# Mixing matrices fetched by index with a gathering DMA per group, in place of a halving of candidates

## The chip, the cores and the metric

One core of a Trainium2 chip runs the program once per launch. The metric is the device time of one execution in microseconds (us); lower is better. The kernel before is given by the median of three timed runs.

## The reference, cut to what matters

```python
# x: (32, 32, 512) f32; itok: (32,) integers 0 to 15; cond_weights: (16, 32, 32)
y = einsum('bct,bcd->bdt', x, cond_weights[itok])      # one 32x32 mixing matrix per batch

def W(w, base):                                       # for w1, w2 and w3, each with its mean
    d = w - base
    return base + mean(abs(d)) * sign(d)              # the mean is over the whole matrix

h = silu(y @ W1.T) * (y @ W3.T)                       # 1024 tokens, 512 -> 1792
out = x + h @ W2.T                                    # 1792 -> 512
```

## The kernel before, in words

There are 1024 tokens of 512 values. 128 of them are a **group** (8 groups, `GROUPS`; `HG` is 4, half of them). A group is four batches of 32 channels, so on the partitions its mix is a 128x128 block-diagonal matrix with four 32x32 blocks, `mix_diag[:, g, :]`. Four TensorE (PE) matmuls per group, with x as the weights and `mix_diag` moving, give y transposed into bank g of PSUM (L357). GpSimd (POOL) zeroes `mix_diag` at the start (L345).

Precision: each f32 operand is split into a high part (rounded to the fast f32 form, a copy on ScalarE, ACT) and a low part (the difference, on VectorE, DVE). A product is high x high, high x low and low x high: three matmuls. `y_group(g)` exists on both engines: ACT copies PSUM to `y_high` (L616), DVE subtracts to `y_low` (L868). `y_copy(g)` (ACT, L626) keeps two groups of full y in SBUF (`y_full`), which also frees their banks.

**How before chooses the mixing matrices.** For every partition all 16 candidates (`choices`, 16 x 32 values) are loaded by one 256 KB DMA (L276). `split_itok` (DVE) takes the index apart into four bits. ACT copies the lower eight candidates for each group of a half (L756), and `pick_mix(half)` (DVE) halves the candidates four times with a predicated copy (L1061: 128x1024, 512, 256 and 128 elements). Then DVE and ACT copy the blocks into `mix_diag` (even ones L1069, odd ones L748), for four groups at once. All this is done twice, for groups 0 to 3 and 4 to 7. Until then PE does 26 warm-up matmuls (`WARM_UP`, L351).

**The stage behind it.** SP loads, in this order, the indices, `choices`, x (two pieces of 1 MB), and then w1 and its mean m1 in nine chunks (the last three are smaller), m1's piece ahead of w1's (L285, L286). PE's order is written out by hand: the eight mixes; `early_base(0)` (24 matmuls of 512 columns on the mean weights of the first 128 rows of w1); `early_sign(0)` (16 on the signs of the difference); `early_base(1)`; `early_sign(1)`, with `mean(gate)` between its two halves, a tiny matmul that adds up the |w1 - m1| sums of all partitions and so needs the last chunk of w1; then `first_pair` (48, with the finished weights), `classic(2, 0)` (12), `first_step(3)`, whose first part is `p1(3)`, and the steps of a one-level Strassen scheme for pairs 3 to 13, then the second product (L544 to L546) to the end.

`early_base(0)` waits for `early_low(0)` (DVE), which waits for `early_high(0)` (ACT, L636), which before waits for both pieces of chunk 0. DVE's list behind the mixes: `y_low` for groups, `early_low`, per chunk `w1_absorb(c)` (w1 - m1, L882, the last two chunks also the sum of magnitudes, L886), with `t_add(0)` (L904) after chunk 4; `absorb(0)` (L927, the first staged difference of w3), `coefficient(gate)` (L934, waits for `mean`), then `first_full`, `first_low`, `early_gate(0)`, `full(2)` and so on to `plain_low(3)` (L982), for which `p1(3)` waits. Each engine works its list strictly in order.

```python
            for g in range(GROUPS):
                pe.wait_ge(even_placed, (g // HG + 1) * PER_GROUP // 2)
                pe.wait_ge(odd_placed, (g // HG + 1) * PER_GROUP // 2)
                pe.wait_ge(x_loaded[g // HG], 16)
```

## Time and profile before

| | |
|---|---|
| median of 3 runs | 244.0 us (243.93 to 244.13) |
| the profiled execution | 243.93 us, span 242.2 us, 1.73 us around it |
| PE busy | 237.7 us (98%) |
| DVE / ACT / POOL busy | 177.3 / 135.7 / 1.2 us |
| chain that ended last | PE 92%, DVE 3%, ACT 3%, DMA 1% |
| DMA | 36.11 MB, mean 149 GB/s |

The span runs from the first to the last instruction of the execution. "L351" is a line of the kernel. An entry of a timeline or of the chain is: start, length, engine, what; in brackets the idle time before it and what ended it. The chain of waits is followed back from the last instruction. "PEclk" is the share of full clock that TensorE was granted. An instruction of the f32 warm-ups or mixes shows as two matmul records.

### The profile page before, as it was taken

The page shows a single profiled execution, that of the slowest core. Times are in us where ns is not written, and L with a number is a line of the kernel's source. Part 1 is how long each engine was busy: PE and PEld are TensorE (multiplying, and loading weights), DVE is VectorE, ACT ScalarE, POOL GpSimd, SP SyncE. Part 2 cuts the span into 40 slices and gives each one's busy share as a digit, 9 for nine tenths or more (in the row PEclk, how much of TensorE's full clock was granted, in tenths as well). Part 3 has the DMA queues.
Part 4 walks back from the last instruction along what each step waited for, and adds up shares of the span by engine and source line. Part 5 has one row for each costly group of instructions (what it writes and reads, how often), then busy time and mean ns, then how long its engine had stood idle before and what let it go on. Part 6 is the DMA issues. An engine that isn't in the chain of part 4 may idle for free.

```text
span 242.2 us, 2926 instructions
## 1 busy us (share of the span) xinstructions
PE 237.7 (98%) x1096; PEld 198.6 (82%) x1096; DVE 177.3 (73%) x214; ACT 135.7 (56%) x188; POOL 1.2 (0%) x5
## 2 busy tenths in 40 slices
PE   8999999999999999999999999999999999999994
PEld 8988888888888788888888888888888888888883
DVE  3989969989889789799999995796863452523053
ACT  5199978698999969985565641541423131322000
POOL 1000000000000000000000000000000000000000
PEclk9999999999999999999999999999999999999999
DMA  6999900467279846636522202020220660000044
GB/s 188 407 410 407 352 16 5 173 190 263 84 279 348 330 165 200 206 121 246 168 97 87 88 0 89 8 78 0 87 89 0 195 239 3 0 0 0 0 176 173
DMA packets 12190, 36.11 MB, mean 149 GB/s; under 512 B 1296, under 2 KB 1808, under 8 KB 12176
## 3 DMA queue, kind: packets, MB, share of 16 engines
q1 hardware_dynamic: 12176, 35.92, 42.2%
q8 instruction: 9, 0.15, 0.3%
q14 instruction: 5, 0.04, 0.1%
HBM read 33.82 MB, written 2.10 MB: 148 GB/s over the span
## 4 chain that ended last, share of the span: by engine, by line
PE 92%; DVE 3%; ACT 3%; DMA 1%; issue 0%; SPq 0%; DVEq 0%
PE psum L450 15%; PE psum L454 14%; PE psum L452 14%; PE psum L545 10%; PE psum L546 10%; PE psum L544 10%; PE psum L383 3%; PE psum L385 3%; PE psum L384 3%; DVE scratch L1061 2%; PE psum L410 2%; PE psum L430 2%; PE psum L411 2%; PE psum L431 2%; PE psum L432 2%; ACT y_high L616 1%
## 5 line engine op out<-in xcount | busy, mean ns | idle before, releaser
L544 PE MATMUL psum<-w_high,y_high 128*128 128x512 f32 x112 | 43.6, 389 | 0.0
L545 PE MATMUL psum<-w_low,y_high 128*128 128x512 f32 x112 | 43.6, 389 | 0.0
L546 PE MATMUL psum<-w_high,y_low 128*128 128x512 f32 x112 | 43.6, 389 | 0.0
L1030 DVE TENSOR_TENSOR y_low<-hidden,y_high 128x1024 fp32r<-128x1024 f32 x14 | 17.0, 1223 | 25.5 <-ACT y_high L740 25.3
L450 PE MATMUL psum<-y_high,w_high 128*128 128x512 f32 x88 | 34.4, 391 | 0.0
L740 ACT CAST y_high<-hidden 128x1024 fp32r<-128x1024 f32 x14 | 14.7, 1055 | 35.0 <-PE psum L546 35.0
L452 PE MATMUL psum<-y_low,w_high 128*128 128x512 f32 x88 | 34.3, 390 | 0.0
L454 PE MATMUL psum<-y_high,w_low 128*128 128x512 f32 x88 | 34.2, 389 | 0.0
L450 PE MATMUL psum<-y_high,plain_w_high 128*128 128x512 f32 x66 | 25.8, 391 | 0.0
L454 PE MATMUL psum<-y_high,plain_w_low 128*128 128x512 f32 x66 | 25.7, 389 | 0.0
L452 PE MATMUL psum<-y_low,plain_w_high 128*128 128x512 f32 x66 | 25.7, 389 | 0.0
L957 DVE SCALAR_TENSOR_TENSOR ring<-sign,coeff,ring 128x1024 f32<-128x1024 fp8e4 x19 | 24.3, 1279 | 0.5 <-ACT sign L657 0.5
L544 PEld LDWEIGHTS psum<-w_high,y_high 128*128 128x128 f32 x112 | 21.0, 188 | 4.4
L545 PEld LDWEIGHTS psum<-w_low,y_high 128*128 128x128 f32 x112 | 21.0, 188 | 4.4
L546 PEld LDWEIGHTS psum<-w_high,y_low 128*128 128x128 f32 x112 | 21.0, 188 | 4.3
L450 PEld LDWEIGHTS psum<-y_high,w_high 128*128 128x128 f32 x88 | 16.5, 188 | 3.5
L454 PEld LDWEIGHTS psum<-y_high,w_low 128*128 128x128 f32 x88 | 16.5, 188 | 3.5
L452 PEld LDWEIGHTS psum<-y_low,w_high 128*128 128x128 f32 x88 | 16.5, 188 | 3.3
L987 DVE TENSOR_TENSOR w_low<-scratch,w_high 128x1024 fp32r<-128x1024 f32 x11 | 13.4, 1222 | 4.0 <-ACT w_high L700 4.0
L1176 DVE TENSOR_TENSOR scratch<-psum,scratch 128x512 f32<-128x512 f32 x8 | 5.4, 692 | 13.5 <-PE psum L546 13.5
L692 ACT CAST w_high<-ring 128x1024 fp32r<-128x1024 f32 x8 | 8.4, 1052 | 11.8 <-DVE ring L957 11.8
L450 PEld LDWEIGHTS psum<-y_high,plain_w_high 128*128 128x128 f32 x66 | 12.4, 188 | 2.8 <-DVE hidden L1004 0.3
(99 smaller groups left out, 412.0 us busy)
## 6 DMA issues: line engine op xcount, KB each, us to landing
ring<-in_m SPq DMA_DIRECT2D x34, 512.0 KB, 4.6
ring<-in_w SPq DMA_DIRECT2D x9, 512.0 KB, 3.8
hidden<-in_w SPq DMA_DIRECT2D x6, 512.0 KB, 13.3
scratch<-in_w SPq DMA_DIRECT2D x5, 512.0 KB, 3.7
hidden<-in_x SPq DMA_DIRECT2D x2, 1024.0 KB, 7.0
scratch<-in_x SPq DMA_DIRECT2D x1, 2048.0 KB, 9.8
out<-scratch SPq DMA_DIRECT2D x8, 256.0 KB, 2.0
hidden<-in_cond_w SPq DMA_DIRECT2D x1, 256.0 KB, 2.8
```

The source lines that it names most:

```text
L383: nc.tensor.matmul(dst, w_high[:, w_set, n], y_high[:, b, :], start=(k == 0), stop=False)
L450: nc.tensor.matmul(dst, high[:, n], y_high[:, b + k, :], start=start and k == 0, stop=False, skip_group_check=True)
L452: nc.tensor.matmul(dst, high[:, n], y_low[:, b + k, :], start=False, stop=False, skip_group_check=True)
L454: last = nc.tensor.matmul(dst, low[:, n], y_high[:, b + k, :], start=False, stop=(k == 1), skip_group_check=True)
L544: nc.tensor.matmul(dst, h_high, w_high[:, w_set, m], start=start, stop=False)
L545: nc.tensor.matmul(dst, h_high, w_low[:, w_set, m], start=False, stop=False)
L546: return nc.tensor.matmul(dst, h_low, w_high[:, w_set, m], start=False, stop=stop)
L692: nc.scalar.copy(plain_parts(HIGH, q), slot(q)[:, 0:n]).then_inc(plain_high_ready, 1)
L740: nc.scalar.copy(h_part(y_high, u), hidden_of(u).rearrange("p (h t) -> p h t", h=2))\
L957: nc.vector.scalar_tensor_tensor(out=slot(q), in0=sign_of(q), scalar=coeff[:, phase:phase + 1], in1=slot(q), op0=ALU.mult, op1=ALU.add).th ...
L987: nc.vector.tensor_tensor(w_low[:, q % 2, :], comb, w_high[:, q % 2, :].bitcast(F32), ALU.subtract)\
L1030: nc.vector.tensor_tensor(h_part(y_low, u), hidden_of(u).rearrange("p (h t) -> p h t", h=2), h_part(y_high, u).bitcast(F32), ALU.subtract)\
```

## The change

What it does:

- **Indices to rows.** POOL makes `first_row` (16 x partition) with an iota, DVE adds the index (one integer add). `cond_w` in DRAM is seen as 2048 rows of 32 values, and POOL issues eight indirect DMAs, one per group, each fetching one row of 128 B for each of 128 partitions.
- **Placing.** `place(g)` (DVE): one predicated copy of 128x128 elements writes the fetched 32 columns where the partition's own batch block lies (`own_batch`, made by five small memsets on POOL). `split_itok`, `pick_mix`, ACT's copies, the copies into blocks, and the load of `choices` are gone.
- **Orders and waits.** PE waits for the mix of each group by itself; x comes in four pieces; 16 warm-ups in place of 26. `early_high` waits for the first piece of m1 alone (`m1_first_in`). `early_base` sums its parts on `y_high` first and its `y_low` part last. `mean(gate)` comes ahead of both halves of `early_sign(1)`. ACT and DVE have new orders of their early lists; `y_low` of groups 0 to 3 is taken from `y_full` in SBUF; `t_add(0)` follows the last chunk, and `absorb(0)` / `signs(0)` follow `full(2)` / `plain_high(2)`.

```diff
-    WARM_UP = 26
+    WARM_UP = 16
...
+        own_batch = sb("own_batch", [P, PER_GROUP], I32)
+        first_row = sb("first_row", [P, GROUPS], I32)
+        row = sb("row", [P, GROUPS], I32)
+        fetched = sb("fetched", [P, GROUPS, C], F32)
...
-        choices = hidden[:, at:at + CANDIDATES * C].rearrange("p (s d) -> p s d", s=CANDIDATES)
...
-        LEFT = CANDIDATES // 2 * HG * C
-        left = [scratch[:, half * LEFT:(half + 1) * LEFT]
-                .rearrange("p (s g d) -> p s g d", s=CANDIDATES // 2, g=HG) for half in range(2)]
...
-        x_loaded = [sem(f"x_loaded{i}") for i in range(2)]
+        x_loaded = [sem(f"x_loaded{i}") for i in range(4)]
+        m1_first_in = sem("m1_first_in")
...
             sp.dma_start(itok[:], cond).then_inc(itok_in, 16)
-            sp.dma_start(choices, cond_w).then_inc(choices_in, 16)
             x_dram = x.rearrange("(g b) c t -> (b c) g t", g=GROUPS)
-            for i in range(2):
-                g = slice(i * HG, (i + 1) * HG)
+            for i in range(4):
+                g = slice(2 * i, 2 * i + 2)
                 sp.dma_start(x_in[:, g, :], x_dram[:, g, :]).then_inc(x_loaded[i], 16)
...
-                sp.dma_start(ring[:, s], m1_flat[:, s]).then_inc(w1_in[c], 16)
+                sp.dma_start(ring[:, s], m1_flat[:, s]).then_inc(m1_first_in if c == 0 else w1_in[c], 16)
                 sp.dma_start(w1_diff[:, s], w1_flat[:, s]).then_inc(w1_in[c], 16)
...
         def _(pool):
+            nc.gpsimd.iota(first_row[:], pattern=[[0, GROUPS]], base=0, channel_multiplier=CANDIDATES)\
+              .then_inc(first_row_ready, 1)
             nc.gpsimd.memset(mix_diag, 0.0).then_inc(diag_zeroed, 1)
+            nc.gpsimd.memset(own_batch[:], 0).then_inc(own_zeroed, 1)
+            pool.wait_ge(diag_zeroed, 1)
+            pool.wait_ge(own_zeroed, 1)
+            for b in range(PER_GROUP):
+                nc.gpsimd.memset(own_batch[b * C:(b + 1) * C, b:b + 1], 1).then_inc(own_ready, 1)
+            pool.wait_ge(own_ready, PER_GROUP)
+            pool.wait_ge(row_ready, 1)
+            matrices = cond_w.rearrange("p s d -> (p s) d")
+            for g in range(GROUPS):
+                nc.gpsimd.indirect_dma_start(fetched[:, g, :], None, matrices,
+                                             bass.IndirectOffsetOnAxis(ap=row[:, g:g + 1], axis=0))\
+                  .then_inc(mix_fetched[g], 16)
...
-                pe.wait_ge(even_placed, (g // HG + 1) * PER_GROUP // 2)
-                pe.wait_ge(odd_placed, (g // HG + 1) * PER_GROUP // 2)
-                pe.wait_ge(x_loaded[g // HG], 16)
+                pe.wait_ge(mix_placed, g + 1)
+                pe.wait_ge(x_loaded[g // 2], 16)
...
             def early_base(u):
+
                 pe.wait_ge(early_low_ready, u + 1)
                 for half in range(2):
+                    pe.wait_ge(y_high_ready, (half + 1) * HG)
+                    pe.wait_ge(y_copied, 1 if u == 0 else 3)
+                    dst = psum[:, BASE_BANKS[u] + half, :]
+                    for k in range(KT):
+                        n = slice(u * UNIT + k * P, u * UNIT + (k + 1) * P)
+                        b = half * KT + k
+                        nc.tensor.matmul(dst, w_high[:, 0, n], y_high[:, b, :], start=(k == 0), stop=False)
+                        nc.tensor.matmul(dst, w_low[:, 0, n], y_high[:, b, :], start=False, stop=False)
                     pe.wait_ge(y_low_ready, (half + 1) * HG)
-                    pe.wait_ge(y_copied, 1 if u == 0 else 3)
-                    whole(psum[:, BASE_BANKS[u] + half, :], 0, u * UNIT, half).then_inc(early_base_summed, 1)
+                    for k in range(KT):
+                        n = slice(u * UNIT + k * P, u * UNIT + (k + 1) * P)
+                        last = nc.tensor.matmul(dst, w_high[:, 0, n], y_low[:, half * KT + k, :], start=False,
+                                                stop=(k == KT - 1))
+                    last.then_inc(early_base_summed, 1)
...
+                        if half == 0:
+                            mean(gate, CHUNKS)
                         pe.wait_ge(early_base_read, half + 1)
-                        if half == 1:
-                            mean(gate, CHUNKS)
...
             def y_copy(g):
 
-                act.wait_ge(y_low_ready, g + 2)
+                if g < HG:
+                    act.wait_ge(y_summed, g + 2)
+                else:
+                    act.wait_ge(y_low_ready, g + 2)
...
             def early_high(u):
-                act.wait_ge(w1_in[0], 32)
+                act.wait_ge(m1_first_in, 16)
...
-            def odd_blocks(half):
-                groups = slice(half * HG, (half + 1) * HG)
-                act.wait_ge(mix_chosen, (half + 1) * BITS)
-                for b in range(1, PER_GROUP, 2):
-                    s = slice(b * C, (b + 1) * C)
-                    nc.scalar.copy(mix_diag[s, groups, s], left[half][s, 0, :, :]).then_inc(odd_placed, 1)
...
-            act.wait_ge(choices_in, 16)
-            for half in range(2):
-                n = CANDIDATES // 2
-                nc.scalar.copy(left[half], choices[:, 0:n, :].unsqueeze(2).to_broadcast([P, n, HG, C]))\
-                  .then_inc(left_copied, 1)
-            act.wait_ge(diag_zeroed, 1)
-            for half in range(2):
-                odd_blocks(half)
-
-            for g in range(HG):
+            y_group(0)
+            y_group(1)
+            y_copy(0)
+            early_high(0)
+            y_group(2)
+            y_group(3)
+            y_copy(2)
+            for g in range(HG, GROUPS):
                 y_group(g)
-            early_high(0)
-            y_group(4)
-            y_group(5)
-            y_copy(0)
-            y_group(6)
-            y_group(7)
             early_high(1)
-            y_copy(2)
+            y_copy(4)
+            y_copy(6)
             early_signs(0)
             w1_abs(0)
             early_signs(1)
             w1_abs(1)
-            y_copy(4)
-            y_copy(6)
             early_read(0)
             for c in range(2, ACT_SUMS):
                 w1_abs(c)
+            w1_signs(1)
             early_read(1)
-            w1_signs(1)
-
-
-            signs(0)
+
...
             plain_high(2)
+            signs(0)
             t_high(0, T1)
...
             def y_group(g):
-                dve.wait_ge(y_high_ready, g + 1)
                 half, t = g // HG, slice(g % HG * P, (g % HG + 1) * P)
-                nc.vector.tensor_tensor(y_low[:, half * KT:(half + 1) * KT, t],
-                                        psum[:, g, :].rearrange("p (k n) -> p k n", k=KT),
+                if half == 0:
+                    dve.wait_ge(y_copied, g // 2 + 1)
+                    full_y = y_full[:, half * KT:(half + 1) * KT, t]
+                else:
+                    dve.wait_ge(y_high_ready, g + 1)
+                    full_y = psum[:, g, :].rearrange("p (k n) -> p k n", k=KT)
+                nc.vector.tensor_tensor(y_low[:, half * KT:(half + 1) * KT, t], full_y,
...
-                dve.wait_ge(w1_in[c], 32)
+                dve.wait_ge(w1_in[c], 16 if c == 0 else 32)
+                if c == 0:
+                    dve.wait_ge(m1_first_in, 16)
...
-            def pick_mix(half):
-                groups = slice(half * HG, (half + 1) * HG)
-                dve.wait_ge(left_copied, half + 1)
-                for i in range(BITS):
-                    n = CANDIDATES >> (i + 1)
-                    if i == 0:
-                        upper = choices[:, n:2 * n, :].unsqueeze(2).to_broadcast([P, n, HG, C])
-                    else:
-                        dve.wait_ge(mix_chosen, half * BITS + i)
-                        upper = left[half][:, n:2 * n, :, :]
-                    nc.vector.copy_predicated(
-                        left[half][:, 0:n, :, :],
-                        bit[:, i, groups].unsqueeze(1).unsqueeze(3).to_broadcast([P, n, HG, C]),
-                        upper).then_inc(mix_chosen, 1)
-
-                dve.wait_ge(mix_chosen, (half + 1) * BITS)
-                for b in range(0, PER_GROUP, 2):
-                    s = slice(b * C, (b + 1) * C)
-                    nc.vector.tensor_copy(mix_diag[s, groups, s], left[half][s, 0, :, :])\
-                      .then_inc(even_placed, 1)
+            def place(g):
+
+                dve.wait_ge(mix_fetched[g], 16)
+                nc.vector.copy_predicated(
+                    mix_diag[:, g, :].rearrange("p (b d) -> p b d", b=PER_GROUP),
+                    own_batch[:].unsqueeze(2).to_broadcast([P, PER_GROUP, C]),
+                    fetched[:, g, :].unsqueeze(1).to_broadcast([P, PER_GROUP, C])).then_inc(mix_placed, 1)
...
             nc.vector.memset(mean_of[:], 1.0 / COUNT).then_inc(const_ready, 1)
-            split_itok()
-            dve.wait_ge(bits_ready, 2 * BITS - 1)
+            dve.wait_ge(itok_in, 16)
+            dve.wait_ge(first_row_ready, 1)
+            nc.vector.tensor_tensor(row[:], itok[:], first_row[:], ALU.add).then_inc(row_ready, 1)
             dve.wait_ge(diag_zeroed, 1)
-            for half in range(2):
-                pick_mix(half)
-
-            for g in range(HG):
-                y_group(g)
+            dve.wait_ge(own_ready, PER_GROUP)
+            for g in range(5):
+                place(g)
+            y_group(0)
+            place(5)
+            y_group(1)
             early_low(0)
-            for g in range(HG, GROUPS):
+            place(6)
+            y_group(2)
+            place(7)
+            for g in range(3, GROUPS):
                 y_group(g)
             for c in range(CHUNKS):
                 w1_absorb(c)
                 if c == 0:
                     early_low(1)
-                if c == 4:
-                    t_add(0)
-
-
-            absorb(0)
+
+            t_add(0)
+
             coefficient(gate, CHUNKS)
             first_full(slice(0, QUAD))
...
             full(2)
+            absorb(0)
             t_add(1)
             early_gate(1)
```

DVE's list at the start of the program, after the constant for the warm-ups. Before (`scratch` holds the candidates that are left):

```order
L1061 COPY_PREDICATED scratch<-bit,hidden 128x1024 [waits left_copied]
L1061 COPY_PREDICATED scratch<-bit,scratch 128x512 [waits mix_chosen]
L1061 COPY_PREDICATED scratch<-bit,scratch 128x256 [waits mix_chosen]
L1061 COPY_PREDICATED scratch<-bit,scratch 128x128 [waits mix_chosen]
L1069 COPY hidden<-scratch 32x4x32 [waits mix_chosen]
L868 TENSOR_TENSOR y_low<-psum,y_high 128x4x128 [waits y_high_ready] x4
L876 TENSOR_TENSOR w_low<-ring,w_high 128x512 [waits early_high_ready]
```

Now, on the same engine, from the placing of group 4 on (`hidden` holds `mix_diag`):

```order
L1052 COPY_PREDICATED hidden<-own_batch,fetched 128x128 [waits mix_fetched4]
L882 TENSOR_TENSOR y_low<-scratch,y_high 128x4x128 [waits y_copied]
L1052 COPY_PREDICATED hidden<-own_batch,fetched 128x128 [waits mix_fetched5]
L882 TENSOR_TENSOR y_low<-scratch,y_high 128x4x128 [waits y_copied]
L889 TENSOR_TENSOR w_low<-ring,w_high 128x512 [waits early_high_ready]
L1052 COPY_PREDICATED hidden<-own_batch,fetched 128x128 [waits mix_fetched6]
L882 TENSOR_TENSOR y_low<-scratch,y_high 128x4x128 [waits y_copied]
L1052 COPY_PREDICATED hidden<-own_batch,fetched 128x128 [waits mix_fetched7]
```

The placing of the last mix now stands behind a `w_low` that waits for m1, and behind the `y_low` of group 2, which waits for the second `y_copy`.

POOL's list now, which before ended with the memset of `hidden`:

```order
L342 ISA
L342 IOTA first_row 128x8
L344 MEMSET hidden 128x1024
L345 MEMSET own_batch 128x4
L349 MEMSET own_batch 32x1 [waits own_zeroed,diag_zeroed]
L349 MEMSET own_batch 32x1 x3
L354 DMA fetched<-in_cond_w,row 128x32 [waits row_ready,own_ready]
L354 DMA fetched<-in_cond_w,row 128x32 x7
```

POOL gets an instruction without a tile (ISA) ahead of its iota, and eight gathers in a row behind its memsets.

## Rows read from the trace of the kernel before

**Rows 1.** The page, part 1: busy us, share of span, instructions.
```profile
PE 237.7 (98%) x1096; PEld 198.6 (82%) x1096; DVE 177.3 (73%) x214; ACT 135.7 (56%) x188; POOL 1.2 (0%) x5
```

**Rows 2.** The chain of waits, 0 to 17 us: start us, us, what.
```profile
1.18 2.81 DMA hidden<-in_cond_w
...
5.19 1.31 DVE scratch L1061
...
12.21 2.06 ACT y_high L616 x4
...
14.28 0.62 ACT w_high L636
14.90 0.97 ACT y_high L616 x2
15.88 0.92 ACT scratch L626
```

**Rows 3.** Timeline of PE: start us, us, engine, line, operation [idle before].
```profile
9.37 7.31 PE L357 MATMUL psum<-hidden 128*128 128x128 f32 x64
16.93 0.47 PE L383 MATMUL psum<-y_high,w_high 128*128 128x512 f32 x1 [0.25 <-ACT scratch L626]
...
33.34 0.28 PE L375 MATMUL psum<-abs_sum,mean_of 128*128 128x9 f32 x2
...
49.09 0.39 PE L450 MATMUL psum<-y_high,plain_w_high 128*128 128x512 f32 x1
```

**Rows 4.** Groups of PE, 0.9:5.5 and 6.5:9.2 us; busy, mean ns.
```profile
L351 PE MATMUL psum<-mean_of 128*128 128x128 f32 x21 | 4.8, 429 | 1.1 <-DVE mean_of L1072 1.1
...
L351 PE MATMUL psum<-mean_of 128*128 128x128 f32 x27 | 3.2, 275 | 0.0
```

**Rows 5.** First m1 piece, last w1 piece: issue, and landing after it.
```profile
L285 SPq DMA_DIRECT2D ring<-in_m x1: 505/505/505, 2.7 to 2.7; - x1
...
DMA to landing us min/median/max: 8.9/8.9/8.9
...
L286 SPq DMA_DIRECT2D hidden<-in_w x1: 1082/1082/1082, 17.8 to 17.8; - x1
...
DMA to landing us min/median/max: 11.3/11.3/11.3
```

**Rows 6.** Busy us per engine, PEclk, DMA share, GB/s of one stretch.
```profile
4.00:27.50 23.50, 23.25 (x151) 21.28 (x151) 20.56 (x29) 17.88 (x31) 0.00 (x0) 1.00 1.04 398
```

**Rows 7.** DMA in 0 to 2.1 us: packets, MB, share; issue to landing.
```profile
q1 hardware_dynamic: 144, 0.00, 3.4%
...
itok<-in_cond SPq DMA_DIRECT2D x1, 4.0 KB, 1.6
```

**Rows 8.** Timeline, 0 to 12 us, of ACT, POOL and SP.
```profile
0.73 1.28 ACT L751 ACT_TABLE_LOAD   x1 [0.73 <-PEq L1214]
0.73 0.95 POOL L345 MEMSET hidden<- 128x1024 f32 x1 [0.29 <-POOLq L1214]
0.73 0.38 SPq L275 DMA_DIRECT2D itok<-in_cond  x1
...
11.45 2.98 SPq L286 DMA_DIRECT2D hidden<-in_w  x1
```

**Rows 9.** DVE groups in 0 to 20 us: busy, mean ns.
```profile
L868 DVE TENSOR_TENSOR y_low<-psum,y_high 128x512 fp32r<-128x512 f32 x8 | 5.1, 685 | 1.0 <-ACT y_high L616 1.0
...
L1061 DVE COPY_PREDICATED scratch<-bit,scratch 128x128 f32<-128x128 int32 x2 | 0.6, 306 | 0.1
```

**Rows 10.** Timeline of DVE, 25 to 49 us.
```profile
25.05 1.22 DVE L904 TENSOR_TENSOR hidden<-scratch 128x1024 f32<-128x1024 f32 x1
...
29.78 0.42 DVE L886 TENSOR_REDUCE abs_sum<-hidden 128x1 f32<-128x256 f32 x1
...
33.66 0.17 DVE L934 TENSOR_REDUCE coeff<-psum 128x1 f32<-128x9 f32 x1 [0.68 <-PE psum L375]
...
47.79 0.95 DVE L982 TENSOR_TENSOR plain_w_low<-ring,plain_w_high 128x768 fp32r<-128x768 f32 x1
```

More of the change, by code:

```diff
@@ L25, in adaln_ffn @@
     CANDIDATES = cond_w.shape[1]
-    BITS = CANDIDATES.bit_length() - 1
     PER_GROUP = P // C
@@ L36, in adaln_ffn @@
     H_SLOTS = 4
-    WARM_UP = 26
+    WARM_UP = 16
     assert UNIT == HIDDEN == HALF == 512 and TILES % 2 == 0 and PER_GROUP * C == P
-    assert CANDIDATES == 1 << BITS and KT == 4
+    assert KT == 4
     gate, up, down = 0, 1, 2
@@ L89, in adaln_ffn @@
         itok = sb("itok", [P, GROUPS], I32)
-        bit = sb("bit", [P, BITS, GROUPS], I32)
-        rest = sb("rest", [P, BITS, GROUPS], I32)
+        own_batch = sb("own_batch", [P, PER_GROUP], I32)
+        first_row = sb("first_row", [P, GROUPS], I32)
+        row = sb("row", [P, GROUPS], I32)
+        fetched = sb("fetched", [P, GROUPS, C], F32)
         at = 0
@@ L143, in adaln_ffn @@
         out_done = sem("out_done")
-        bits_ready = sem("bits_ready")
-        left_copied = sem("left_copied")
-        mix_chosen = sem("mix_chosen")
-        even_placed = sem("even_placed")
-        odd_placed = sem("odd_placed")
+        own_zeroed = sem("own_zeroed")
+        own_ready = sem("own_ready")
+        first_row_ready = sem("first_row_ready")
+        row_ready = sem("row_ready")
+        mix_fetched = [sem(f"mix_fetched{i}") for i in range(GROUPS)]
+        mix_placed = sem("mix_placed")
         const_ready = sem("const_ready")
@@ L1032, in hidden_low @@
                   .then_inc(h_low_ready, 1)
-            def split_itok():
-                dve.wait_ge(itok_in, 16)
-                value = itok[:]
-                for i in range(BITS):
-                    weight = CANDIDATES >> (i + 1)
-                    if i > 0:
-                        dve.wait_ge(bits_ready, 2 * i)
-                    nc.vector.tensor_scalar(bit[:, i, :], value, weight, None, ALU.is_ge)\
-                      .then_inc(bits_ready, 1)
-                    if i < BITS - 1:
-                        dve.wait_ge(bits_ready, 2 * i + 1)
-                        nc.vector.scalar_tensor_tensor(out=rest[:, i, :], in0=bit[:, i, :],
-                                                       scalar=-float(weight), in1=value,
-                                                       op0=ALU.mult, op1=ALU.add)\
-                          .then_inc(bits_ready, 1)
-                        value = rest[:, i, :]
```

2 lines of the change are left out of this document (removed).

## The prediction

> **What bounds the kernel now.** I read the page first: TensorE (PE) is busy for 237.7 of 242.2 us [rows 1], so only time in which PE does nothing useful can be won. The timeline of PE shows where that is. Its first matmul of the dense part (L383) starts at 16.93 us [rows 3]. Ahead of it stand only warm-ups and the eight mixes, and the mixes are 7.31 us of work for 64 records [rows 3], 0.91 us a group. From 16.93 us on I find no idle time of PE that matters: 72 matmuls of 512 columns lie between L383 and the mean (L375) at 33.34, 0.228 us apart [rows 3]. So the end of the kernel is the start of L383 plus a fixed train. I write T for that start; before, T is 16.93.
>
> The chain of waits says what sets T: the load of the candidates (2.81 us), the halving on DVE (its longest piece 1.31), then ACT's list: four roundings of y (2.06), the rounding of the first mean weights (0.62), two more roundings (0.97) and the copy of y (0.92) [rows 2]. The change takes out the first two links. The question is which chain comes next, and how soon a wait behind T takes the gain back.
>
> **The change, part by part.** All times are against the profiled execution, 243.93 us with a span of 242.2; the median of the three runs is 244.0, 0.07 more.
>
> *Candidates and halving gone.* This ends the old chain; it gives back DVE and ACT time that lay ahead of the mixes. 262 KB less in front of x and m1 is 0.66 us at 398 GB/s [rows 6].
>
> *The gathers' own traffic.* Eight gathers bring 1024 rows and some completions, about 1150 packets. The only small packets ahead of 2.1 us are those of the indices: 144 took 3.4% of 2.1 us on the 16 engines [rows 7], 0.07 us. Eight times as many are 0.57 us. So the loads of w1 end about where they did, 0.1 to 0.3 us earlier with x issued 0.4 us sooner.
>
> *The first piece of m1.* It was issued at 2.66 and landed 8.9 us later, at 11.56 [rows 5]. Less 0.66, plus 0.5 for seven of eight gathers, less 0.2 for the earlier issue, is 11.2 us.
>
> *ACT's and DVE's list behind it.* Rounding the mean weights (0.62) [rows 2] ends at 11.8; the roundings of groups 2 and 3 (0.97) [rows 2] at 12.8; the copy of those two groups (0.92) [rows 2] at 13.7. `y_low` of group 2 waits for that copy, 0.69 us [rows 9], 14.4. The last placing stands right behind it in DVE's list, a predicated copy of 128x128, 0.31 us [rows 9], 14.7; then the last group's mix on PE, 0.91, 15.65. Four hand-overs between engines (L383 began 0.13 after ACT's copy ended at 16.80 [rows 2, 3]) add 0.2: **T = 15.85**, 1.08 us earlier.
>
> *The gathers.* The trace shows no gather. POOL starts at 0.73; its memset of `mix_diag` is 0.95 [rows 8], the iota and five small memsets I estimate at 1.1 together, between nothing and one more memset of 0.95 for each of iota and the rest: the first gather starts at 2.8. The price d of one gather on POOL lies between the shortest issue on SP, 0.38, and the longest, 2.98 [rows 8]. I take 1.1, as SP's issue when its queue is full (1.08) [rows 5] is the nearest thing to work spent on descriptors. From the end of an issue to landing: the indices landed 1.6 us after an issue of 0.38 [rows 7, 8], so 1.2; on busy engines I take 2.0. The eighth matrix is then there at 2.8 + 8 x 1.1 + 2.0 = 13.6. Its placing is not due before 14.4, so the gathers are hidden, by 0.8 us, up to d = 1.2.
>
> *Fewer warm-ups.* 16 instructions are 32 records. The early ones are 21 in 4.45 us, the late ones 27 in 2.7 us [rows 4], so twice as fast; the profile calls the granted clock 1.00 throughout, and the spacing says that PE ran at the lower level up to about 6 us. 32 records end at 6.9 us, and the first matrix is placed at 6.3. No gap, and nothing is paid.
>
> *The mean.* The last piece of w1 landed 11.3 us after its issue at 17.84 [rows 5], at 29.14; the last sum on DVE ended 1.06 later, at 30.20 [rows 10]. Now that is 29.9. The mean's place on PE is one half of a sign product (8 matmuls, 1.82 us) earlier: T + 16.41 - 1.82 = 30.44. Not waited for, by 0.5 us.
>
> *DVE behind the mean.* Before, DVE works without a pause from the coefficient (33.66) to the end of `plain_low(3)` at 48.74 [rows 10], 15.08 us, and `p1(3)` starts on PE at 49.09 [rows 3], only 0.35 later. Now `t_add(0)` (1.22) [rows 10] stands between the last sum and the coefficient, so the coefficient is at 31.1, and `absorb(0)` adds about 1.15: ready at 31.1 + 15.08 + 1.15 = 47.3. PE wants it at 49.09 - 1.08 = 48.0. Hidden, by 0.7 us. If PE came a microsecond earlier still, this would be late.
>
> *The order of `early_base`*, the split of x and the other reorderings change no count and lie ahead of a PE that has enough work; I put them at nothing. They are what lets `early_base(0)` start on four groups' high parts; its low parts are due 1.8 us later.
>
> **Sum:** 243.93 - 1.08 = 242.85, 242.9 against the median of 244.0.
>
> **The rivals.**
>
> *Capped at the weights.* If m1 lands sooner and T comes before 15.3, the mean waits for w1's last chunk. Then 33.34 - 1.82 - 29.9 = 1.6 us are won and no more, and `p1(3)` is wanted at 47.5 with DVE ready at 47.3. **242.3.** For it: the mean's margin is only 0.5 us. Against it: the m1 chain is long.
>
> *The gathers are slow, and the kernel slower.* T = (last landing) + placing 0.31 + mix 0.91 + 0.15. It is set by the gathers once d is over 1.2; at d = 1.35 T is 16.93 and nothing is won; at d = 1.5, well inside the bounds, T = 2.8 + 12 + 2.0 + 1.37 = 18.17: **245.2**. Place: POOL's queue, where nothing runs beside the gathers and each of eight adds its share. For it: 128 separate rows each, on an engine that did 1.2 us of work so far. Against it: they are issued early, and DVE's own list is not ready sooner.
>
> *DVE holds POOL up.* DVE's placings read two tiles in SBUF, and so does `y_low` of groups 0 to 3 now, which read PSUM before [rows 9]. If each such instruction stops POOL's descriptors for its length, six placings and two `y_low` are 6 x 0.31 + 2 x 0.69 = 3.2 us within the gathers' time: the last landing moves to 16.8, T to 18.2, **245.2** again. Nothing in the trace speaks for or against, as POOL and DVE do not meet there. The rule: by the Trainium skill, Advanced Engine Details and Errata, GPSIMD Details, the two share a read and a write interface, and an instruction of DVE with two inputs in SBUF conflicts.
>
> *Code of POOL comes first.* The order shows an instruction without a tile ahead of the iota. The nearest row is ACT's table load, 1.28 us [rows 8]: first gather at 4.1, last landing at 14.9, T = 16.25, 0.7 us won, 243.3. The Trainium skill, GPSIMD Engine Reference, section 2.1 (Instruction dispatch), gives about 6 us for the first call of freshly loaded code; by that the last landing would be 19.6 and the time about 248. No row of this trace shows it.
>
> *It changes nothing:* T between 16.45 and 17.4, which wants d from 1.29 to 1.41. **244.0.**
>
> **How the numbers follow.** A measurement of this kernel can tell about 0.2%, 0.49 us, from no change. The forecast (0.5 to 1.3 us won) has 0.42, the cap at the weights 0.20, no change 0.13, slow gathers 0.14, DVE against POOL 0.07, POOL's code at its long price 0.04. Faster 0.62, same 0.13, slower 0.25. The range goes from the cap with 0.1 to spare, 242.2, to the two slower cases at 245.2; outside are d over 1.5 and the code load, together about 0.15.
>
> **What would show it.** In the profile after: PE's first 512-column matmul at 15.5 to 16.2 us; DVE's last placing waiting for no DMA, but behind `y_low`; ACT idle ahead of the rounding of the mean weights, ended by the DMA of m1 near 11.2; eight gathers about 1.1 us apart; the mean without a wait ahead of it near 30.4; no idle PE at `p1(3)` near 48.0. It is wrong if the last placing's idle time is ended by the gather's DMA (then d or its landing was mis-sized), if PE idles ahead of the mean (the cap), or if PE idles between mixes for long enough that the spacing of matmuls behind T doubles again.

## The result, and the profile after

The changed kernel takes **247.37 us** (median of 5 runs, 246.69 to 248.38) against 244.08 (5 runs, 243.93 to 244.37): a ratio of 1.0139, 95% interval 1.0123 to 1.0155. It is slower by 3.3 us, where 1.1 us less was forecast and the range ended at 245.2. Its profiled execution is the slowest of the five, 248.38 us, 4.45 above the one of before. It is read here; a second profile of the same kernel, 247.42 us, stands with the experiments.

Of the page, the busy times and the granted clock in 40 slices:

```profile
PE 238.5 (97%) x1076; PEld 199.3 (81%) x1076; DVE 171.6 (70%) x204; ACT 132.8 (54%) x182; POOL 9.3 (4%) x19
...
PEclk9869999999999999999999999999999999999999
```

The span is 246.6 us, 4.4 longer, at nearly the same work of PE [rows 1]. New is the third and fourth slice of the clock: 8 and 6 tenths. The timeline of PE, of the mixes and the first matmul of 512 columns:

```profile
11.19 10.15 PE L367 MATMUL psum<-hidden 128*128 128x128 f32 x64 [3.73 <-DVE hidden L1052]
21.10 0.47 PE L409 MATMUL psum<-y_high,w_high 128*128 128x512 f32 x1
```

These are the answers to [rows 3, 4]. The dense part starts at 21.10 and not at 16.93, 4.17 us later, and the forecast had 15.85. PE sat idle for 3.73 us ahead of the first mix, and the eight mixes take 10.15 us in place of 7.31. From there on the distance is carried to the end, with 0.2 us more by then. The mean and the first matmul of `p1(3)`:

```profile
35.74 0.28 PE L385 MATMUL psum<-abs_sum,mean_of 128*128 128x9 f32 x2
...
53.21 0.39 PE L472 MATMUL psum<-y_high,plain_w_high 128*128 128x512 f32 x1
```

The mean was at 33.34 and would be 1.82 earlier by its new place: 4.22 late. `p1(3)` was at 49.09: 4.12 late. So nothing of importance is won or lost behind the start of the dense part, and the loss is made in the first 21 us.

The timeline of POOL, the iota, the first gather and the last; then, from POOL's gathers, the time from issue to landing of the first and of the last:

```profile
0.85 0.12 POOL L342 IOTA first_row<- 128x8 int32 x1 [0.40 <-POOLq L1203]
...
3.42 1.10 POOL L354 DMA_INDIRECT fetched<-in_cond_w,row  x1 [0.87 <-POOL own_batch L349]
...
12.32 0.94 POOL L354 DMA_INDIRECT fetched<-in_cond_w,row  x1 [0.30 <-issue]
```

```profile
DMA to landing us min/median/max: 7.3/7.3/7.3
...
DMA to landing us min/median/max: 5.8/5.8/5.8
```

The gathers start at 3.42, 1.25 apart (0.94 busy, 0.30 between), and the first one lands only at 10.7, 7.3 us after its issue, the last at 12.32 + 5.8 = 18.1. DVE's timeline shows who waits:

```profile
2.37 0.17 DVE L1060 CUSTOM_DVE_ANT_0 row<-itok,first_row 128x16 uint16<-128x16 uint16 x1 [1.36 <-DMA itok<-in_cond]
...
10.84 0.58 DVE L1052 COPY_PREDICATED hidden<-own_batch,fetched 128x128 f32<-128x128 int32 x2 [8.30 <-DMA fetched<-in_cond_w,row]
...
19.22 0.69 DVE L882 TENSOR_TENSOR y_low<-scratch,y_high 128x512 fp32r<-128x512 f32 x1 [0.36 <-ACT scratch L651]
19.83 0.30 DVE L1052 COPY_PREDICATED hidden<-own_batch,fetched 128x128 f32<-128x128 int32 x1
```

The rows are numbered at 2.5, then DVE is idle for 8.30 us, up to the landing of the first matrix. The last placing (19.83) does not wait for its gather any more; it comes behind the `y_low` of 19.22, which waited for ACT's copy of mixes that PE did slowly. So in this kernel the start of the dense part is set by the first matrices, which come late, and by the slow mixes after them; the last gather alone would have let it start near 19.5 (18.1, and 1.37 for placing, mix and hand-over as the prediction has them). PE, DVE, ACT and the granted clock, by stretches (columns as in [rows 6]):

```profile
8.00:9.00 1.00, 0.00 (x0) 0.00 (x0) 0.00 (x0) 0.00 (x0) 0.70 (x2) 1.00 1.08 379
...
10.00:11.00 1.00, 0.00 (x0) 0.00 (x0) 0.17 (x1) 0.00 (x0) 0.76 (x1) 0.50 1.03 400
...
16.50:17.00 0.50, 0.50 (x5) 0.50 (x5) 0.45 (x1) 0.50 (x3) 0.00 (x0) 0.78 0.94 357
```

PE did nothing from 7.5 us on. The granted clock is 1.00 up to 9, 0.50 at 10 to 11, that is the lower of its two levels (1.2 and 2.4 GHz), and it comes back in the stretch from 16.5 to 17 (0.78 as a mean). So most mixes ran at the lower level.

### The profile page after: what moved, and what is told of

The parts are those of the page before. It is cut to its first block, busy times and chain, and to the rows that moved or that the text cites. A ratio compares the mean times of both kernels' runs of the same rounds, so it can differ in the third digit from the quotient of the medians.

```text
span 246.6 us, 2889 instructions
## 1 busy us (share of the span) xinstructions
PE 238.5 (97%) x1076; PEld 199.3 (81%) x1076; DVE 171.6 (70%) x204; ACT 132.8 (54%) x182; POOL 9.3 (4%) x19
## 4 chain that ended last, share of the span: by engine, by line
PE 87%; DMA 5%; ACT 3%; issue 2%; DVE 1%; POOL 1%; SPq 0%; POOLq 0%; DVEq 0%
PE psum L472 12%; PE psum L476 12%; PE psum L474 12%; PE psum L567 10%; PE psum L566 10%; PE psum L568 10%; PE psum L367 4%; DMA fetched<-in_cond_w,row 3%; DMA ring<-in_m 3%; PE psum L432 2%; PE psum L433 1%; PE psum L409 1%; PE psum L410 1%; PE psum L414 1%; PE psum L395 1%
## 5 line engine op out<-in xcount | busy, mean ns | idle before, releaser
L472 PEld LDWEIGHTS psum<-y_high,w_high 128*128 128x128 f32 x88 | 16.5, 188 | 3.5 <-ACT psum L735 0.2
L476 PEld LDWEIGHTS psum<-y_high,w_low 128*128 128x128 f32 x88 | 16.5, 188 | 3.5
L474 PEld LDWEIGHTS psum<-y_low,w_high 128*128 128x128 f32 x88 | 16.5, 188 | 3.3
```

Source lines behind the costliest of these rows:

```text
L472: nc.tensor.matmul(dst, high[:, n], y_high[:, b + k, :], start=start and k == 0, stop=False, skip_group_check=True)
L474: nc.tensor.matmul(dst, high[:, n], y_low[:, b + k, :], start=False, stop=False, skip_group_check=True)
L476: last = nc.tensor.matmul(dst, low[:, n], y_high[:, b + k, :], start=False, stop=(k == 1), skip_group_check=True)
```

## The experiments

Two theories of the late matrices stood at the start: **Q**, the rows of a gather wait on the DMA engines behind the loads that SP has issued, and **S**, a gather takes that long by itself. Beside them **K**, the idle of PE costs the clock, and the question of what the new lists are worth.

**34 warm-ups in place of 16.**

```diff
-    WARM_UP = 16
+    WARM_UP = 34
```

> The changed kernel with 34 warm-up instructions in place of 16, so that TensorE works without a pause until the first mixing matrix is placed (11.19 us in the changed kernel's trace, idle from 7.46). Theory K (the pause costs the clock): the granted clock stays at 1.00, the eight mixes take about 7.3 us of work and not 10.15, and are then held by the gathers alone: the last one lands at 18.1, so the first matmul of 512 columns starts at 18.1 + 0.35 + 1.05 = 19.5 in place of 21.35; time 246.5 us, 0.8 below the changed kernel's median and 1.8 below its profiled execution. Rival (the mixes are slow because they wait for matrices, and the clock is only a witness): mixes still end near 21, time unchanged at 247.4.

Measured: 246.54 us (246.28 to 247.58, 4 runs), ratio 1.0123, 1.0099 to 1.0147. PE's timeline, two groups of mixes and the first dense matmul:

```profile
10.67 6.59 PE L367 MATMUL psum<-hidden 128*128 128x128 f32 x48 [0.34 <-DVE hidden L1052]
17.50 2.05 PE L367 MATMUL psum<-hidden 128*128 128x128 f32 x16 [0.25 <-DVE hidden L1052]
19.31 0.47 PE L409 MATMUL psum<-y_high,w_high 128*128 128x512 f32 x1
```

The granted clock of the run is 1.00 and a mix that has its matrix takes about 1.0 us (two of them, 16 records, in 2.05). The dense part starts at 19.31, and the last matrix landed at 17.7. K holds in the profile: 1.8 us of the start of the dense part against the first profile, of which some 0.4 may be the gathers, as the last one landed that much earlier here (17.7 against 18.1). The granted clocks of the timed runs agree: 0.984 or 0.993 in all ten of the changed kernel, 0.998 to 1.00 in all four here. The times themselves do not show it: the interval of this kernel overlaps that of the changed one, and a second set of runs of the changed kernel, below, has a median of 246.68.

**Gathers alone.** SP's loads of x, m1 and w1 wait until all matrices are there.

```diff
             x_dram = x.rearrange("(g b) c t -> (b c) g t", g=GROUPS)
+            sp.wait_ge(mix_fetched[GROUPS - 1], 16)
             for i in range(4):
```

> The changed kernel in which SP holds back all loads of x, m1 and w1 until the eighth gather has landed; nothing but the indices is moved beside the gathers. Slower as a whole, only the gathers are read. Theory Q (the rows wait on the DMA engines behind SP's bulk loads, which are issued first): issue to landing falls from 7.3 to 5.5 us to about 2 to 2.5 us each, first matrix at about 5.5 to 6 us. Rival S (the software path is that slow by itself, generation of descriptors and first use included): it stays at 5.5 to 7.3 us. Theory P (pace): either way the eight issues stay 1.25 us apart (0.94 busy and 0.30 between), as SP's queue has no part in them.

Measured: 255.72 us as a whole in its one run, as the loads come late. Issue to landing of the first gather and of the last, and the software queue from 5.0 to 5.5 us (packets, MB, share):

```profile
DMA to landing us min/median/max: 2.4/2.4/2.4
...
DMA to landing us min/median/max: 2.3/2.3/2.3
...
q0 software_dynamic: 29, 0.02, 20.7%
```

All eight landed 2.2 to 2.4 us after their issue. S is out. The same view of the changed kernel, 3 to 8 us and 8 to 9 us:

```profile
q1 hardware_dynamic: 912, 1.77, 102.3%
...
q1 hardware_dynamic: 147, 0.36, 97.4%
q0 software_dynamic: 26, 0.01, 10.4%
```

With the loads there, POOL had issued three gathers by 8 us and was at the fourth, and not one of their packets had moved; alone, 29 packets moved in 5.0 to 5.5. The wait is behind the issue. It is not a strict order of issue either: the second gather, issued at 4.83, landed 6.3 us later, at 11.1, and the first piece of m1, issued before it at 3.19, 8.5 us later, at 11.7:

```profile
DMA to landing us min/median/max: 6.3/6.3/6.3
...
DMA to landing us min/median/max: 8.5/8.5/8.5
```

The issues of the gathers start at the same pace in both, 1.25 to 1.32 us apart after the first (1.40).

**x only.** m1 and w1 are held in the same way, x is not.

```diff
+            sp.wait_ge(mix_fetched[GROUPS - 1], 16)
             for c in range(CHUNKS):
```

> The changed kernel in which SP issues x (2 MB, four pieces) as before but holds m1 and w1 back until the eighth gather has landed. Theory Q: the first gathers wait behind x, so the first matrix lands at about 8 to 9 us, and the later gathers, issued from 7.3 us on with x through, take about 2 to 2.5 us to land; the last one lands near 14.5. Rival S: 5.5 us or more for each of the later ones too, last landing near 18.

Measured: 251.16 us in its one run. Issue to landing of the first gather and of the fourth:

```profile
DMA to landing us min/median/max: 5.5/5.5/5.5
...
DMA to landing us min/median/max: 2.2/2.2/2.2
```

The first four, issued at 3.72, 5.12, 6.37 and 7.62, take 5.5, 4.3, 3.2 and 2.2 us and so come in together, at 9.2 to 9.8, when x is ending; from the fourth on it is 2.2 to 2.3. Q, again, and the last matrix is there at 12.65 + 2.3 = 14.95.

**A bounded number of loads in flight.** Each load of x, m1 and w1 waits until the third (then the second) load before it has landed, with 22 (18) warm-ups.

```diff
+            def hold():
+                if len(landed) >= DEPTH:
+                    sp.wait_ge(*landed[-DEPTH])
...
+                hold()
                 sp.dma_start(x_in[:, g, :], x_dram[:, g, :]).then_inc(x_loaded[i], 16)
+                landed.append((x_loaded[i], 16))
```

> The changed kernel with SP holding each load of x, m1 and w1 until the third load before it has landed (about 1.5 MB in flight, in place of all that SP can issue), and 22 warm-ups. In the run with the gathers alone they landed 2.3 us after their issue, with everything in flight 5.4 to 7.3. If the wait grows with what SP has in flight (theory Q in its simple form): issue to landing about 3.5 us, first matrix near 7.5, last near 15.8, first 512-column matmul near 17.2; the loads keep close to 400 GB/s; time 244.2 to 244.8. If the wait is set by something that a short queue does not change (a fixed share that the engines give the two queues): still 5.5 us or more, last landing near 18 and time 246.5.

Measured: 248.8 us (247.41 to 250.46, 4 runs), ratio 1.0222, 1.017 to 1.0273; the profile is of the fastest of them, and what sets the others 0.4 to 3.1 us apart from it no profile shows. Landing of the eighth gather, and the stretch from 15 to 20 us:

```profile
DMA to landing us min/median/max: 5.5/5.5/5.5
...
15.00:20.00 5.00, 3.77 (x27) 3.31 (x27) 3.84 (x8) 2.58 (x5) 0.00 (x0) 1.00 0.84 307
```

The wait is shorter, 4.2 to 5.5 us, but not 3.5, and the loads fall to 307 GB/s, against 398 [rows 6]. The dense part starts at 19.27, no earlier than with the 34 warm-ups, and PE sits idle for 0.98 ahead of the mean.

> As the run with three loads in flight, but with two (about 1 MB) and 18 warm-ups. Theory Q: issue to landing about 3 us, last matrix near 15.3, first 512-column matmul near 16.8, which by itself would be level with the kernel before; but each load takes 1.3 us at 400 GB/s and about 2 us to start and report, so the loads now lose a part of their rate, the last piece of w1 lands 1 to 4 us later than 29.1 and the mean waits for it: time 244.5 to 248. Rival (fixed share): gathers still at 5.5 us.

Measured: 259.48 us (258.41 to 260.34, 4 runs), ratio 1.064. Landing of the first gather, the same stretch, and the mean on PE:

```profile
DMA to landing us min/median/max: 2.7/2.7/2.7
...
15.00:20.00 5.00, 5.00 (x39) 4.67 (x38) 4.09 (x9) 4.38 (x8) 0.00 (x0) 1.00 0.80 252
...
44.16 0.57 PE L397 MATMUL psum<-abs_sum,mean_of 128*128 128x9 f32 x2 [11.15 <-DVE abs_sum L912]
```

The first gather lands after 2.7 us, the later ones after 3.9 to 5.0, and the loads run at 252 GB/s. The dense part starts at 18.24, 1.4 us behind the expectation, and the mean waits 11.15 us for the last chunk of w1. The wait of the gathers does fall with what is in flight, by less than I had reckoned, and every step of it is paid for in the loads. Holding SP back is no way out here.

**DVE at work beside the gathers.** A memset, three additions and four copies of 128x1024 in SBUF, ahead of the first placing.

```diff
+            for i in range(3):
+                nc.vector.tensor_tensor(scratch[:, PAIR:2 * PAIR], scratch[:, 0:PAIR], scratch[:, 0:PAIR],
+                                        ALU.add).then_inc(busy, 1)
+                dve.wait_ge(busy, 2 + i)
+            for i in range(4):
+                nc.vector.tensor_copy(scratch[:, PAIR:2 * PAIR], scratch[:, 0:PAIR]).then_inc(busy, 1)
+                dve.wait_ge(busy, 5 + i)
```

> The changed kernel with useless work for DVE from 2.5 us on, where it sat idle until the first matrix landed: a memset, three additions of 128x1024 with both inputs in SBUF (1.2 us each) and four copies of 128x1024 in SBUF. My prediction had a rival in which such work holds POOL up. If it does: the gathers that run beside the additions or the copies take longer than 0.94 us, by up to the length of what they overlap, and their starts move apart from 1.25. If it does not: 0.94 and 1.25 throughout, landings as in the changed kernel.

Measured: 246.97 us in its one run. DVE's additions and copies, and one gather beside the additions and one beside the copies:

```profile
3.64 3.75 DVE L1065 TENSOR_TENSOR scratch<-scratch 128x1024 f32<-128x1024 f32 x3
7.42 2.88 DVE L1069 COPY scratch<-scratch 128x1024 f32<-128x1024 f32 x4
...
6.07 0.94 POOL L355 DMA_INDIRECT fetched<-in_cond_w,row  x1 [0.30 <-issue]
...
8.56 1.12 POOL L355 DMA_INDIRECT fetched<-in_cond_w,row  x1 [0.30 <-issue]
```

Beside the additions (two inputs in SBUF) a gather stays at 0.94 to 0.95 us; beside the copies (one input) two take 1.12, and the next, at 11.42 beside two placings, 1.05. In the changed kernel DVE was idle beside the first six gathers, and its placings ran beside the last two (the rows at 10.84 above and at 12.89 here), which stayed at 0.94:

```profile
12.89 0.30 DVE L1052 COPY_PREDICATED hidden<-own_batch,fetched 128x128 f32<-128x128 int32 x1 [0.46 <-DMA fetched<-in_cond_w,row]
```

So the rival of the prediction, a gather held up for the length of each such instruction, 3.2 us in all, is not there: the most seen is 0.18 us for a gather.

**Four gathers.** The matrices of groups 0 to 3 are fetched and placed again for groups 4 to 7, with 34 warm-ups; the right matrices of groups 4 to 7 are left out.

```diff
-            for g in range(GROUPS):
+            for g in range(HG):
                 nc.gpsimd.indirect_dma_start(
```

> The changed kernel with 34 warm-ups that fetches the matrices of groups 0 to 3 only and places them a second time for groups 4 to 7 (what is left out: the right matrices of groups 4 to 7). Four gathers are issued by 8.3 us and landed by 13. If the pace of eight gathers sets the start of the dense part even with the clock kept up: the mixes then run without a pause from the first matrix on, 10.7 + 7.3 = 18.0 or a little more for DVE's list, in place of 19.3: 1.0 to 1.3 us faster than the run with 34 warm-ups, 245.1. If it is the first landing and ACT's and DVE's lists alone, the time stays at 246.3.

Measured: 245.59 us in its one run. PE's mixes and the start of the dense part:

```profile
10.70 5.72 PE L367 MATMUL psum<-hidden 128*128 128x128 f32 x48
...
18.58 0.48 PE L409 MATMUL psum<-y_high,w_high 128*128 128x512 f32 x1
```

0.73 us are won against the 34 warm-ups with eight gathers, between the two expectations. So the second four cost 0.7 (one profile of each, so this size is rough); the other 1.65 us over 16.93 remain with four gathers that are all there by 12.5: the first matrix comes at 10.2, the mixes start at 10.70, and from there to the dense part are 7.9 us.

**The other half of the change alone:** halving, candidates and 26 warm-ups as before, everything else as changed. The part of ACT's list, against the changed kernel:

```diff
+            act.wait_ge(choices_in, 16)
+            for half in range(2):
+                n = CANDIDATES // 2
+                nc.scalar.copy(left[half], choices[:, 0:n, :].unsqueeze(2).to_broadcast([P, n, HG, C]))\
+                  .then_inc(left_copied, 1)
+            act.wait_ge(diag_zeroed, 1)
+            for half in range(2):
+                odd_blocks(half)
             y_group(0)
             y_group(1)
             y_copy(0)
```

> The other half of the change alone: candidates, halving and 26 warm-ups as before, but x in four pieces, the early rounding waiting for m1 only, early_base on the high parts first, the mean ahead of both halves of early_sign(1), and the new lists of ACT and DVE with t_add(0) and absorb(0) moved. If the loss lies in the gathers alone (my theory): the mixes end at 16.68 as before and the first 512-column matmul starts there, at about 16.7 in place of 16.93: time 243.7 to 244.1, and at any rate not above 244.5. Rival (the new lists cost time behind the mixes, at the mean or at p1(3)): 245 or more with the first 512-column matmul near 17.

Measured: 243.87 us (243.66 to 244.04, 10 runs) against 243.91, ratio 0.9993, 0.9983 to 1.0002. The mixes, the start of the dense part, the first matmul of `early_sign(0)`, the first of `p1(3)`, and DVE's first `y_low`:

```profile
8.81 7.38 PE L358 MATMUL psum<-hidden 128*128 128x128 f32 x64 [0.16 <-issue]
16.08 0.50 PE L400 MATMUL psum<-y_high,w_high 128*128 128x512 f32 x1
...
22.20 0.50 PE L423 MATMUL psum<-y_high,plain_w_high 128*128 128x512 f32 x1 [0.27 <-ACT plain_w_high L659]
...
48.88 0.39 PE L463 MATMUL psum<-y_high,plain_w_high 128*128 128x512 f32 x1
...
14.13 1.29 DVE L890 TENSOR_TENSOR y_low<-scratch,y_high 128x512 fp32r<-128x512 f32 x2 [2.20 <-ACT scratch L644]
```

So the loss lies in the gathers alone, with what they do to PE's clock. The dense part starts 0.85 us earlier than before, but 0.56 of that is no gain of the lists: the same 26 warm-ups took 7.60 us here and 8.48 before, and so the mixes started at 8.81 and not at 9.37. And `p1(3)` comes only 0.21 earlier: PE waits at `early_sign(0)` and inside `early_base(0)` for a DVE that sat idle 2.20 us ahead of its first `y_low`.

**The same, with two roundings moved.** ACT rounds groups 0 and 1 ahead of the odd blocks of the second half.

```diff
-            for half in range(2):
-                odd_blocks(half)
+            odd_blocks(0)
             y_group(0)
             y_group(1)
+            odd_blocks(1)
             y_copy(0)
```

> The run with the halving and the new lists, with one more move: ACT rounds groups 0 and 1 ahead of its copies of the odd blocks of the second half, for which it waited 2.76 us in that run. That run started the dense part at 16.08, as soon as the mixes allow, but lost 0.66 us again by 22.2: DVE began its y_low at 14.13 after 2.2 us of idling behind ACT's copy of y, so the first difference of w1 was late and with it the signs for which PE waited 0.27. If that reading holds: y_low begins about 1 us earlier, PE does not wait at early_sign(0), p1(3) starts at 48.3 to 48.6 in place of 48.88, time 243.3 to 243.6. Rival (the mean waits for the last chunk of w1, so nothing is left to win): 243.8 to 243.9 with a wait of PE ahead of the mean.

Measured: **243.41 us** (242.85 to 243.96, 12 runs) against 243.97, ratio 0.9974, 0.9964 to 0.9985: faster than both kernels. Its interval just touches that of the run with the lists alone (0.9983 to 1.0002). The same rows but for `early_sign(0)`, at which PE no longer waits:

```profile
9.43 7.31 PE L358 MATMUL psum<-hidden 128*128 128x128 f32 x64
16.49 0.48 PE L400 MATMUL psum<-y_high,w_high 128*128 128x512 f32 x1
...
48.59 0.39 PE L463 MATMUL psum<-y_high,plain_w_high 128*128 128x512 f32 x1
...
13.76 1.29 DVE L890 TENSOR_TENSOR y_low<-scratch,y_high 128x512 fp32r<-128x512 f32 x2 [1.90 <-ACT scratch L644]
```

The dense part starts at 16.49, later than in the run before, as the warm-ups took 8.54 us here and the mixes started at 9.43, and still `p1(3)` is 0.29 us earlier. In place of the expected microsecond DVE's first `y_low` came 0.37 earlier; counted from the start of the mixes it came 0.99 earlier (4.33 us behind it against 5.32), so the later mixes hid the rest. That PE's wait at the signs went is shown. Against before, the dense part starts 0.44 us earlier and `p1(3)` 0.50.

**The changed kernel again.**

> The changed kernel once more, to have its time and a second profile beside the others. Its first profile had a granted clock of 0.984 and was the slowest of five. If the place at which the clock comes back differs between executions, the eight mixes take another time than 10.15 us here, and the first 512-column matmul moves with them; by the other runs' median of 247.4 I expect it near 20.3 to 20.5.

Measured: 246.68 us (246.28 to 247.64, 5 runs), ratio 1.0114, 1.0096 to 1.0131; the profiled execution 247.42. PE's mixes and the dense part, and the granted clock from 11 to 12 and from 15 to 16 us:

```profile
11.16 9.46 PE L367 MATMUL psum<-hidden 128*128 128x128 f32 x64 [4.47 <-DVE hidden L1052]
20.38 0.48 PE L409 MATMUL psum<-y_high,w_high 128*128 128x512 f32 x1
...
11.00:12.00 1.00, 0.84 (x6) 0.84 (x7) 0.39 (x2) 0.00 (x0) 0.79 (x1) 0.83 1.03 389
...
15.00:16.00 1.00, 1.00 (x10) 1.00 (x10) 0.19 (x1) 1.00 (x3) 0.00 (x0) 0.96 1.09 406
```

The landings are those of the first profile (7.1 to 5.4 us after issue). PE was idle for longer, from 6.69 on, and yet the clock fell later, at 11 to 12 us in place of 9 to 10, and it is back at 15 to 16 us, not at 16.5; the mixes take 9.46. The dense part starts at 20.38, and 243.93 + (20.38 - 16.93) = 247.38 is within 0.04 of its time. So part of the scatter of the changed kernel's runs has its place there.

## Why the prediction was wrong, by its own steps

The frame held: the end is the start of the dense part plus a fixed train. 4.17 us later at the start are 4.4 in the span, 3.45 are 3.4 in the second profile, 2.38 are 2.3 with 34 warm-ups.

**The gathers: the step that failed.** The last matrix was forecast for 13.6 and came at 18.1, 4.5 us later. Three terms:

- *From issue to landing*, 2.0 after the end of an issue. That is what the gathers do alone (2.3 from the start of an issue). Beside SP's loads it was 5.8 from the start, 4.9 from the end of an issue for the last: +2.9. For the first it was 6.2 from the end: +4.2. I had taken it from the landing of the indices [rows 7], at a time when nothing else was in flight. This term decides. The runs with the gathers alone, with x alone and with bounded loads show that the loads in flight cause it.
- *The pace d*, 1.1 forecast, 1.25 measured (0.94 and a pause of 0.30): +1.0 over eight, with 0.7 shown by the run of four gathers.
- *The first issue*, 2.8 forecast, 3.42 measured: +0.6. POOL was done with its memsets at 2.56 and DVE with the row numbers at 2.54; the issue came 0.87 after that, a time that no row of before showed.

The rival "the gathers are slow" had the right direction and the right instructions, but its price was put on the pace, on POOL's queue, where the larger part lay behind the issue; it had T at 18.17 for d = 1.5. A path that neither the forecast nor the rival added up is that of the first matrix: forecast for 6.3, it was placed at 11.1 (10.84 and some 0.3), and with the 7.3 us of mixes behind it T is about 18.4, whatever the pace of the others and even at the full clock. The run of four gathers shows it, with T at 18.58. By an estimate from the run with the gathers alone, the last matrix at 14.8 gives T = 14.8 + 1.37 = 16.2, so even an undisturbed gather would have won 0.7 and not 1.1.

**"Fewer warm-ups: no gap, and nothing is paid"** failed too, as it rested on the first matrix at 6.3. The gap was 3.73 us, the clock went to its lower level, and the mixes took 2.84 us more. In T it is up to 1.8 in the first profile and 1.07 in the second, against the run with 34 warm-ups.

**The signs of being wrong** did not catch it as they were written. The last placing did not wait for its gather, as was forecast for the case that all goes well; it was the first one that waited, 8.30 us. PE did not idle ahead of the mean. And the doubled spacing stood in the mixes, before T, behind an idle time that lay ahead of them and not between them; behind T the matmuls were 0.23 us apart as ever.

**ACT's and DVE's list behind m1** was not what set T. m1's first piece landed at 3.19 + 8.5 = 11.7 (11.2 forecast), and ACT rounded it at 16.40, for want of mixes.

**The mean and DVE behind it** were not put to the test by the changed kernel: PE waited for neither, but at times 4 us late. The length of DVE's list was right: from the coefficient (36.06) to the end of `plain_low(3)` (52.28) are 16.22 us, and the forecast had 15.08 + 1.15. With T at 16.49, in the last run with the halving, PE did not wait for the mean either, at 31.12. But the worth of an early T was overstated. In the halving run with the new lists T was 16.08 and `p1(3)` won 0.21, not 0.85: the signs of the first chunk came late, behind DVE. The forecast of T = 15.85 would have met the same list. This is inferred, as no run with gathers reached such a T.

**Candidates and halving gone, traffic of the gathers:** in the changed kernel the software queue moved 0.13 MB in 256 packets, where I had reckoned 1150; it did not matter.

**DVE holds POOL up** is refuted for the additions and worth at most 0.18 us a gather beside copies, and at most 0.11 beside placings. The Trainium skill, Advanced Engine Details and Errata, GPSIMD Details, names DVE instructions with two inputs in SBUF as conflicting with POOL's. On these gathers the trace does not show it for the additions, which are of that kind: 0.94 to 0.95 us beside them, and the measurement decides.

**Code of POOL comes first** did not happen: the iota took 0.12 us right at 0.85, and the first gather 1.10 against 0.94 for the others. The longest idle time of POOL before it was 0.87.

A gather alone at 2.2 to 2.4 us is close to the Trainium skill's fit for such DMAs (DMA: Bandwidth & Descriptors, Anatomy of one DMA, 2.0 us plus bytes over 436 GB/s; by that, an estimate, 2.04 for 16 KB). The same page, Queues, rings and completion order, says that an engine takes turns between its queues packet by packet. By that a gather's packet would wait for about one packet of the other queue at each turn, an estimate; measured were 3 to 5 us more beside unbounded loads, and the measurement decides. That the loads in flight cause the wait is shown; why it is so long, and why it shrinks only partly with three or two loads in flight, stays open.

## What to carry to other kernels

A small DMA that something waits for must be priced beside what is in flight when it is issued: here 2.3 us alone were 5.4 to 7.3 beside loads at 400 GB/s. A latency read in a quiet stretch, as that of the indices was here, is a lower bound and no estimate. Add up the path of the first arrival as well as that of the last: the first one here moved the start of eight mixes. When the producer of a stage comes later, TensorE's wait can cost clock on top, 1.1 to 1.8 us here, unless it is filled. And when a wait is taken away, look for the engine that idles next: the new lists alone showed nothing (0.9993), and with two roundings moved on ACT as well they won 0.56 us (0.9974).

## What the runs showed of the hardware

- An indirect DMA of 128 rows of 128 B holds POOL 0.94 us in most cases (up to 1.05; the first one 1.10; 1.12 beside DVE's copies), and the next starts 0.30 us after it. With SP's loads or without them that made 1.24 to 1.36 us from start to start.
- It lands 2.2 to 2.4 us after its issue alone, 5.4 to 7.3 with SP's loads unbounded, 4.2 to 5.5 with three of 0.5 MB in flight, 2.7 to 5.0 with two, in one profile each. In the changed kernel no packet of the software queue moved before 8 us, though the first issue was at 3.42.
- With three loads of 0.5 MB in flight the loads ran at 307 to 334 GB/s between 10 and 20 us, with two at 252 to 259, with no bound near 400.
- In the changed kernel PE was idle from 7.46 to 11.19. Its granted clock was 1.00 up to 9 us, 0.94 at 9 to 10, 0.50 from 10 to 16.5, 0.78 at 16.5 to 17 and 1.00 from 17; in the second profile, with PE idle from 6.69 to 11.16, it was 1.00 up to 11, 0.83 at 11 to 12, 0.50 from 12 to 15 and 0.96 at 15 to 16.
